# First steps of a feed forward inside the last five batches of the attention ahead of it

**Profile.** One profiled execution on the slowest core, in us unless ns is written; L12 is line 12 of the kernel. 1 busy time (PEld: TensorE's weight loads), 2 busy tenths in 40 slices (PEclk: granted clock), 3 DMA queues, 4 the chain that ended last, 5 costly groups with the idle time before them and its releaser, 6 DMA issues. The chain is left out here.

```text
span 3300.1 us, 57515 instructions
## 1 busy us (share of the span) xinstructions
PE 2993.9 (91%) x21843; PEld 1751.6 (53%) x21844; DVE 2122.0 (64%) x2722; ACT 1509.8 (46%) x2607; POOL 928.3 (28%) x1387
## 2 busy tenths in 40 slices
PE   7999979999899869999995999799999997979997
PEld 4444323333566558888884776222222225767775
DVE  5666779997555533444534445999999992651167
ACT  3323328776332133333332332399999985321132
POOL 4454523333200001112110355323333331001164
PEclk9999969998999989999997999799999997989998
DMA  4223535554300053545433123423333333349976
GB/s 125 82 84 88 162 83 151 157 161 132 120 31 12 3 152 115 162 124 158 138 115 114 46 83 89 116 90 96 96 92 103 96 106 99 107 143 379 388 240 175
DMA packets 371013, 413.55 MB, mean 125 GB/s; under 512 B 62561, under 2 KB 247393, under 8 KB 369506
## 3 DMA queue, kind: packets, MB, share of 16 engines
q1 hardware_dynamic: 214672, 253.56, 24.9%
q10 hardware_dynamic: 133538, 99.12, 9.8%
q0 software_dynamic: 22528, 57.19, 5.6%
HBM read 299.82 MB, written 108.92 MB: 124 GB/s over the span
## 5 line engine op out<-in xcount | busy, mean ns | idle before, releaser
L238 DVE TENSOR_REDUCE c_maxes<-c_s 128x2 f32<-128x1024 f32 x768 | 899.5, 1211 | 40.0 <-PE c_s L228 38.5
L523 ACT ACTIVATE c_probs<-c_st 128x512 f32<-128x512 f32 x1536 | 834.4, 597 | 174.3 <-PE c_st L445 162.3
L462 PE MATMUL c_o<-c_probs,c_v_aug 128*32 128x256 f32 x6144 | 502.3, 399 | 45.4 <-ACT c_o_raw L533 27.5
L228 PE MATMUL c_s<-c_k_st,c_q_st 48*128 48x512 bf16 (+1 forms) x1536 | 345.6, 447 | 42.4 <-DVE c_maxes L238 35.9
L445 PE MATMUL c_st<-c_q_st,c_k_st 51*128 51x512 bf16 (+1 forms) x1536 | 323.3, 397 | 5.0 <-DVE c_y L566 4.7
L228 PEld LDWEIGHTS c_s<-c_k_st,c_q_st 48*128 48x128 bf16 (+1 forms) x1536 | 101.6, 129 | 377.4 <-issue 234.0
L462 PEld LDWEIGHTS c_o<-c_probs,c_v_aug 128*32 128x32 f32 x6144 | 124.8, 109 | 320.0 <-issue 218.3
L3163 DVE TENSOR_TENSOR f_w_lo<-f_w_raw,f_w_hi 128x1536 fp32r<-128x1536 f32 x64 | 117.1, 1830 | 108.1 <-ACT f_w_hi L3084 108.0
L445 PEld LDWEIGHTS c_st<-c_q_st,c_k_st 51*128 51x128 bf16 (+1 forms) x1536 | 145.1, 130 | 54.7 <-issue 22.5
L3230 POOL CAST f_parts<-f_ctx 128x512 bf16<-128x512 f32 x16 | 12.2, 764 | 446.7 <-DMA f_ctx<-in_ctx 446.7
L3084 ACT ACTIVATE f_w_hi<-f_w_raw 128x1536 fp32r<-128x1536 f32 x64 | 95.2, 1488 | 91.8 <-PE f_out_ps L3034 59.1
(11 more groups left out here) (433 smaller groups left out, 5947.0 us busy)
## 6 DMA issues: line engine op xcount, KB each, us to landing
f_w_raw<-in_f_win ACTq DMA_DIRECT2D x94, 256.0 KB, 3.1
f_w_raw<-in_f_wup ACTq DMA_DIRECT2D x94, 256.0 KB, 3.4
f_w_raw<-in_f_wdown ACTq DMA_DIRECT2D x94, 256.0 KB, 3.7
c_o_dram<-c_o_raw SPq DMA_DIRECT2D x64, 256.0 KB, 2.8
f_x<-x_dram SPq DMA_DIRECT2D x48, 256.0 KB, 3.9
c_k_dram<-f_parts ACTq DMA_DIRECT2D x96, 128.0 KB, 2.5
c_q_dram<-a_parts SPq DMA_DIRECT2D x96, 128.0 KB, 2.4
c_q_st<-c_q_dram SPq DMA_DIRECT2D x128, 96.0 KB, 2.2
```

What stands on the lines that cost most here:

```text
L228: mm = nc.tensor.matmul(s1_ps[:, i, half, :], q_st[r:r + ROWS, s, i, tt * P:(tt + 1) * P], k_st[r:r + ROWS, s, i, :], start=True, stop=True)
L238: nc.vector.tensor_reduce(maxes[:, j % 2, :].rearrange("p (h r) -> p h r", h=2)[:, :, i * KT + tt], s1_ps[:, i, :, :], AX.X, ALU.max).then ...
L462: mm = nc.tensor.matmul(o_ps[32 * h:32 * h + 32, queries], v_aug[:, (j // NG) % NBS, st, head_of(j, h), :], probs[:, (st * 4 + i * 2 + hal ...
L523: nc.scalar.activation(probs[:, e % 8, :], st_ps[:, st_bank(j, e), :], ACT.Exp).then_inc(exp_done, 1)
```

**Old kernel.**

| | us |
|---|---|
| median of 3 runs | 3292.71 |
| lowest and highest run | 3287.04, 3300.40 |
| the profiled execution | 3301.93 |
| its span, as the profile counts it | 3300.1 |
| mean granted TensorE clock in it | 0.952 of full |

**Reference program.**

```python
h1 = rmsnorm(x, ln1_w)
mod = tanh(attention(h1) @ A)            # "gate attention": 16 heads of 32, causal, 16 columns
h = rmsnorm(x, ln2_w)
low = (h @ A) * 0.1 * mod @ B            # rank 16
y = (silu(h @ W_in.T + low) * (h @ W_up.T)) @ W_down.T      # 2048 hidden units
```

**Change tried.** The feed forward is no longer called after the gate attention. `gate_attention` gets an argument `follow`; its main block becomes a function `attend_here(lead)`, which is handed to `feed_forward`, and that calls it with a `Lead` object whose methods put pieces of the feed forward into the batches 9 to 15. Afterwards the feed forward's own block starts at step 3 (`EARLY` = 3). The hidden parts get four buffers each instead of two, h and its parts are separate tensors for odd and even groups, all tiles are placed by hand so that the lead's tiles don't overlap what the attention still uses, and gate and up have their first banks where `proj_ps` was. In every group the gate product at its first step now waits for the modulation before its 12 matmuls rather than after them. In the feed forward's own block, group 0's start is gone and SP loads h and mod of group 1 at once.

Calls in the attention's loop (whitespace left out of the diff; DVE and ACT likewise):

```diff
 (SP, end of batch b)
+                        if b == 9:
+                            sp.wait_ge(rms_done, B)
+                            for i in range(2):
+                                sp.wait_ge(h_stored[i], 16 * (B // 2))
+                        if b == 11:
+                            sp.wait_ge(v_full, 12)
+                        lead.sync(sp, b)
 (PE, batch b)
                     scores_t(b)
                     project_first(c)
+                        if b >= 11:
+                            pe.wait_ge(v_done, b + 1)
+                            lead.gate_side(pe, b)
                     if b > 0:
                         modulate(b - 1)
                     values(b)
                     if b + 1 < B:
                         scores(b + 1)
                     project_second(c)
+                        if b >= 11:
+                            pe.wait_ge(qk_done, 2 * B)
+                            lead.up_side(pe, b)
                     if b + 1 < B:
                         transpose_max(b + 1)
+                            if b >= 11:
+                                lead.wait_bank_free(pe, b)
                         project_v(b + 1)
...
+                    lead.downs(pe, (0, 1))
                 modulate(B - 1)
+                    lead.downs(pe, (2,))
 (ACT, batch b)
                     for j in range(NJ):
                         exps(b, j)
+                        lead.scalar_first(act, b)
                     if b > 0:
                         tanh(b - 1)
+                        lead.scalar_second(act, b)
                     if b + 1 < B:
                         take_v(b + 1)
+                        lead.scalar_last(act, b)
 (DVE, batch b)
+                        lead.vector_first(dve, b)
                     if b + 1 < B:
                         row_max(b + 1)
                         split_max(b + 1)
                     normalize(b)
+                        lead.vector_last(dve, b)
```

What they do (the new class in `feed_forward`; `low_rank`, `gate_product`, `up_product`, `down`, `silu` and the rest are the old inner functions, moved out of the block):

```diff
+        def gate_product(pe, n, g, f):
+            if f == 0:
+                pe.wait_ge(b_lo_done, 1)
+                pe.wait_ge(mod_ready, g + 1)
+            product(gate_ps(n), IN, n, g % 2, True)
+            nc.tensor.matmul(gate_ps(n)[:, :], b_st[:, f * P:(f + 1) * P], mod_st[:, :], start=False, stop=True
+                             ).then_inc(gate_full, 1)
...
+            def sync(self, sp, b):
+                if b == 9:
+                    load_h(sp, 0)
+                    sp.dma_start(a_w[:, :, :], a_d).then_inc(a_ld, 16)
+                    load_weights(sp, 0)
+                if b == 10:
+                    load_weights(sp, 1)
+                    sp.wait_ge(mod_zero, 1)
+                    load_mod(sp, 0)
+                if b == 11:
+                    sp.dma_start(b_raw[:, :], b_d).then_inc(b_ld, 16)
+                    load_weights(sp, 2)
+                if b == 12:
+                    load_weights(sp, 3)
+                if b == 13:
+                    load_weights(sp, 4)
+                if b == 15:
+                    load_weights(sp, 5)
+
+            def gate_side(self, pe, b):
+                if b == 11:
+                    low_rank(pe, 0)
+                elif b - 12 < EARLY:
+                    gate_product(pe, b - 12, 0, b - 12)
+
+            def wait_bank_free(self, pe, b):
+                if b == 11:
+                    pe.wait_ge(ha_taken, 1)
+                else:
+                    pe.wait_ge(silu_done, b - 11)
+
+            def up_side(self, pe, b):
+                n = b - 11
+                if n < EARLY:
+                    pe.wait_ge(w_hi_done, n + 1)
+                    pe.wait_ge(w_lo_done, n + 1)
+                    if n == 0:
+                        pe.wait_ge(h_hi_done, 1)
+                        pe.wait_ge(h_lo_done, 1)
+                    else:
+                        pe.wait_ge(hidden_done, n)
+                    up_product(pe, n, 0)
...
+            def scalar_first(self, act, b):
+                if 12 <= b < 12 + EARLY:
+                    silu(act, b - 12)
+
+            def scalar_second(self, act, b):
+                if b == 11:
+                    mod_high(act, 0)
+                    act.wait_ge(b_ld, 16)
+                    nc.scalar.activation(b_st[:, :], b_raw[:, :], ACT.Copy).then_inc(b_hi_done, 1)
+                if 12 <= b < 12 + EARLY:
+                    hidden_high(act, b - 12)
+
+            def scalar_last(self, act, b):
+                if b == 10:
+                    h_high(act, 0)
+                    weights_hi(act, 0)
+                if b == 11:
+                    weights_hi(act, 1)
+                if b == 12:
+                    weights_hi(act, 2)
+                if b == 14:
+                    weights_hi(act, 3)
+
+            def vector_first(self, dve, b):
+                if b == 11:
+                    mod_product(dve, 0)
+                if 12 <= b < 12 + EARLY:
+                    hide(dve, b - 12)
+                if b == 15:
+                    weights_lo(dve, 3)
+
+            def vector_last(self, dve, b):
+                if b == 9:
+                    nc.vector.memset(mod[:, :, :], 0.0).then_inc(mod_zero, 1)
+                if b == 10:
+                    h_low(dve, 0)
+                    weights_lo(dve, 0)
+                if b == 11:
+                    mod_low(dve, 0)
+                    dve.wait_ge(b_hi_done, 1)
+                    nc.vector.tensor_tensor(b_st[32:32 + R, :], b_raw[32:32 + R, :], b_st[32:32 + R, :], ALU.subtract
+                                            ).then_inc(b_lo_done, 1)
+                    weights_lo(dve, 1)
+                if 12 <= b < 12 + EARLY:
+                    hidden_low(dve, b - 12)
+                if b == 12:
+                    weights_lo(dve, 2)
...
 (ACT, the feed forward's own block)
-                load_weights(0)
-                load_weights(1)
-                h_high(0)
-                for n in range(2):
-                    weights_hi(n)
-                    load_weights(n + 2)
...
+                load_ctx(0)
+                weights_hi(act, 4)
+                load_weights(act, 6)
```

**Estimate beforehand.** TensorE, busy 91% of the span, was taken as the bound, so only its idle or slow-clock time could be won. 52.1 us less 16.2 gave 35.9 off the 3292.71 median: 3257 us, range 3245 to 3272.

**Outcome.** Change in run time: -1.1%.

| | kernel before | kernel after |
|---|---|---|
| median, us (8 runs each) | 3296.56 | 3261.69 |
| lowest and highest run | 3287.04, 3315.36 | 3249.64, 3277.30 |
| the profiled execution | 3301.93 | 3256.28 |
| its span | 3300.1 | 3254.4 |
| mean granted TensorE clock in it | 0.952 | 0.962 |

The ratio is 0.9894, 95% interval 0.9861 to 0.9927: of 3292.71 us that is 34.9 us less, between 24.0 and 45.8. The prediction was 35.9 us and 3257.

What follows compares the result with a forecast made beforehand.

Steps and rivals of the forecast that it cites:

- Batch 11: Gate attention batch given the low-rank product and up product 0: 17.0 us instead of 15.42, with 0.5 for the modulation load.
- Batch 12: Gate attention batch where PE waits for b's load, copy and low half, then runs gate product 0 cold: 25.5 us.
- Batch 13: Gate attention batch with Silu among the exponentials: table loads mostly covered, sums wait 0.9 us for tanh; 16.8 us.
- Batch 14: Gate attention batch without an up product: wait of 2.62 us for maxima, half the v product's clock dip; 16.4 us.
- Batch 15 and closing: Last gate attention batch with three downs: exponentials 1.1 us later, tanh about 1.2 later, third down hidden; 16.6 us.
- The block: Feed forward's own block: opens at 1185.6, 16.2 us later; ScalarE's 11 us preparing hidden 3 covered by PE's 11.4.
- The sum: Whole kernel: 52.1 us saved at most, less 16.2 for the later opening, gives 35.9 us.
- (a): Rival, batches 11 to 15: b lands beside work, PE stays warm, tables hide; 4 to 5 us growth, 3245; chance 0.09.
- (b): Rival: handover costs about twice, b takes 9.4 us, tanh reloads, products run cold; 12 to 18 more, 3272; chance 0.18.
- (c): Rival, batches 13 to 15: a switch of tables costs twice its load; 3263; chance 0.05.
- (d): Rival: PE stays at its lower clock from batch 12's stall through batch 15, 47 us more, 3304; chance 0.04.
- (e): Rival: block opens with step 3 but ACT's chain starts cold; gain shrinks to some 10 us, 3283; chance 0.04.

Runs made afterwards that it cites:

- e1: The changed kernel with low-rank matrix b loaded in batch 9 into its own place, its splits left where they were; median 3252.95 us, ratio 0.9889.
- e2: e1 plus b's copy and low half and the modulation's low half moved earlier, modulation loaded ahead of weights 1; median 3254.37 us, ratio 0.9887.
- e5: e2 with ScalarE's split of weights 3 moved from the end of batch 14 to behind batch 15's tanh; median 3245.02 us, ratio 0.9867.
- e3: The changed kernel with Exp in place of Silu in the lead's three steps, so its six table loads go; 3258.04 us.
- e6: The changed kernel with the gate product's waits for b's low half and the modulation moved behind its 12 matmuls; 3259.68 us, ratio 0.9906.
- e8: e2 unchanged, run again on another chip beside the changed kernel; median 3254.49 us, ratio 0.9875.

**Why the prediction was right, and where it was off.**

**Batch 11** (17.0 predicted, 16.87): the modulation product began 10.8 us after the batch, at 1084.96, and the 0.5 us charged for it showed as a wait of 0.15 us in the row at 1088.10.

**Batch 12** (25.5, 25.36): every link was where the working put it. b was issued behind the maxima and landed 5.1 us later (5.0 taken, bounds 3.1 and 9.4), PE stood for 7.65 us (7.3), the cold product took 4.82 (5.33). ScalarE's row of the copy in the kernel after:

```profile
1096.72 1.91 ACT L3152 ACTIVATE f_b_st<-f_b_raw 80x2048 fp32r<-80x2048 f32 x1 [10.41 <-DMA f_b_raw<-in_f_b]
```

SP's row of the load that it waits for:

```profile
1091.64 0.44 SPq L3107 DMA_DIRECT2D f_b_raw<-in_f_b  x1
```

The one thing that the working didn't see is what stood behind that wait: e1 and e2 show a further queue, VectorE's above all, worth more (5.2 us) than the load (3.8 to 4.2).

**Batch 13** (16.8, 16.45): six table loads, three each way, as counted; tanh ended 7.6 us after the batch, 7.8 in the working, but PE came to the sums only at 7.4, not 6.9, so they waited 0.23 us for it and not 0.9.

**Batch 14** (16.4, 17.39): the term mis-sized is the v product's clock. I took half of the dip of the earlier trace rows; the product took 4.32 us at 0.64, the whole dip. It is a term with two values: behind the same hole of 2.7 us for the maxima the batch took 17.3 to 17.6 in six of eight executions and 16.04 and 16.05 in two (e2, e5). Half the dip is not a value that occurs, and the mean of the eight is 17.1. Both values stood in the trace of the kernel before: behind waits of 2.62 and 2.63 us its batches 11 to 13 took 15.4 to 15.6 us at a clock of 0.88 to 0.90, and its batch 14, which the working doesn't use, took 14.08 at 1.00:

```profile
1139.83:1153.91 14.08, 10.25 (x138) 6.58 (x137) 6.15 (x12) 2.77 (x6) 0.00 (x0) 1.00 0.01 2
```

**Batch 15 and closing** (16.6, 20.01): the step that failed. The exponentials start 3.48 us after the batch (1153.72 against 1150.24) instead of 2.37 in batch 11 of the kernel before, the 1.1 forecast. But "together that ends tanh about 1.2 later" did not hold: the last tanh starts 15.89 us after the batch, and 12.60 in the kernel before, so 3.3 later. The rows of the exponentials, the normalizing and the last tanh in the kernel after:

```profile
1153.72 2.06 ACT L1292 ACTIVATE g_probs<-g_sc 128x512 f32<-128x512 f32 x4
...
1162.91 0.69 DVE L1373 TENSOR_TENSOR g_o_norm<-g_o,g_recip 128x512 f32<-128x512 f32 x1
...
1166.13 0.27 ACT L1299 ACTIVATE g_mod<-g_misc 16x128 f32<-16x128 f32 x1 [10.23 <-PE g_misc L1222]
```

Of the 3.3 us, 1.1 is the delay of the exponentials. Some 1.6 was left out: behind its hole of 2.30 us PE runs values and sums at 0.52, in 3.50 us instead of e5's 1.87. Some 1.5 is PE's own work: the two downs take 5.67 us (1159.38 to 1165.05) where the hole that they fill had 4.19, so PE comes to the last modulation 1.4 us after VectorE has its rows ready at 1163.60. The modulation at full clock gives 0.8 back (1.05 instead of 1.89). The terms that the working names come to some 1.5 by themselves and not 1.2. And "the third down lies beside tanh, the store and the closing" was wrong: that down ends at 1169.04, after the store, issued at 1166.42, has landed (in 1.3 us), and PE's next row starts 1.21 later; from the start of tanh at 1166.13 to 1170.25 pass 4.1 us where 2.85 were counted: 1.3 us.

**The block** (16.2 us later than before in the gate attention, cover taken as nothing): the thin cover held. The fourth down follows the up product of step 4 at 1181.75 without idle time, while VectorE's low half for it ended at 1181.58, 0.17 us earlier.

**The sum**: 52.1 us at most, 35.9 forecast, 32.1 and 32.8 measured in the stretch. The miss of 3 to 4 us is batch 14's clock (1.0) and batch 15 (3.4), less 0.6 in batches 11 to 13. The total of 3261.69 lies 4.7 above the forecast and inside the range; that the total is so close is partly luck, since the parts outside the stretch differ by more than that between two executions of one kernel.

**Rivals.** (a), a free handover at 3245, is what e5 comes near: with b ready and weights 3 out of the way batch 11 to the block's first product takes 83.10 us, 7 more than the 76.05 up to the feed forward's opening before, where (a) had 4 to 5 more. That e5's median is 3245.02 is in part luck: it comes from another chip, and totals move by more than the 2 to 3 us between the two. (b), twice the price at 3272, had cold v products and got one of its two; b landed in 5.1 us, tanh reloaded nothing and the block's first steps ran warm. (c) is refuted by e3. (d), the lower clock kept to the end, is refuted by batch 13's 1.00 right behind the stall. (e), that ScalarE's chain starts the block cold, is refuted by PE's rows from 1170.25 on.

**What to carry to other kernels.**

When work is moved under another loop, look at the turn of the in-order queues into which each operand's load, copy and split falls, and have the operands of the first moved product ready a batch ahead: here that took 9 us out of batch 12 and put some 0.5 into batch 11. Keep moved splits behind the operation that the next matmul waits for; two small delays, each hidden when alone, cost 2.7 us together. Judge such edits by the length of the rewritten stretch in the trace, since totals of one kernel differ here by some 30 us.

**What the runs showed that was not expected.**

A shorter hole was followed by a longer stay at the lower clock: after 7.65 us gate product 0 ran at 0.63 (the kernel after), after 5.91 us its 12 matmuls all ran at 0.50 (e6). And the same hole gives either level. The second four matmuls of batch 14's v product, behind a wait of 2.72 us for the maxima, in e2:

```profile
1142.48 1.08 PE L1155 MATMUL g_proj<-g_w_lo,g_x_hi 128*128 128x512 f32 x4
```

and in e8, the same kernel:

```profile
1148.64 1.91 PE L1155 MATMUL g_proj<-g_w_lo,g_x_hi 128*128 128x512 f32 x4
```

So a hole's length alone doesn't tell what it costs; what else decides was not tried and stays open. The load of b took 5.1 us to land behind the maxima, with one step's weights behind it, but 8.2 (e1, e8) and 7.6 us (e2) in batch 9, where weights 0 stand ahead of it on the queue: earlier was slower, and it cost nothing because nobody waited.
